# Gated attention with routing: routing and weight steps in other places, silu result in PSUM

**Trace summary.** How to read it: one execution, slowest core, us unless ns; L and a number is a source line. 1 busy time by engine, 2 the same in 40 slices (tenths; PEclk the granted TensorE clock), 3 DMA queues, 4 the chain that set the end, 5 groups by cost and what they waited for, 6 DMA issues and landing times. The chain is left out here.

```text
span 903.7 us, 17510 instructions
## 1 busy us (share of the span) xinstructions
PE 662.1 (73%) x5854; PEld 491.4 (54%) x5854; DVE 563.4 (62%) x1236; ACT 448.4 (50%) x605; POOL 459.7 (51%) x548
## 2 busy tenths in 40 slices
PE   2498898884775999990589889883369129999920
PEld 1244444443674999990235455543259119999910
DVE  4287885763792676661668888664676107667616
ACT  1245565664753777770242332104658207777714
POOL 5632455766643566662324443224477744666630
PEclk9699998997986999996699999986569659999965
DMA  7900000001122133322101000000031122323209
GB/s 209 263 1 0 1 1 24 24 24 35 37 72 71 58 93 91 91 70 62 33 16 45 26 23 0 1 1 1 16 91 49 50 65 60 94 86 93 79 32 270
DMA packets 69214, 53.30 MB, mean 59 GB/s; under 512 B 8656, under 2 KB 62672, under 8 KB 68880
## 3 DMA queue, kind: packets, MB, share of 16 engines
q1 hardware_dynamic: 54064, 29.95, 12.7%
q0 software_dynamic: 9088, 18.70, 6.2%
q10 hardware_dynamic: 5984, 3.61, 1.3%
HBM read 29.47 MB, written 24.87 MB: 60 GB/s over the span
## 5 line engine op out<-in xcount | busy, mean ns | idle before, releaser
L1657 POOL DMA_INDIRECT yt<-ffn_ys,ffn_xg x156 | 158.0, 1013 | 107.9 <-DVE ffn_ys L1800 82.9
L1670 ACT ACTIVATE ffn_hs<-ffn_psH,scal 128x1024 f32<-128x1024 f32 x110 | 122.5, 1114 | 130.9 <-PE ffn_psH L1856 72.3
L1870 PE MATMUL ffn_psY<-W,ffn_hh 128*128 (+1 forms) x1760 | 167.9, 221 | 12.8 <-DVE ffn_hl L1786 12.8
L1786 DVE SCALAR_TENSOR_TENSOR ffn_hl<-ffn_hs,scal,ffn_hh 128x1024 f16<-128x1024 f32 x110 | 141.2, 1283 | 37.9 <-ACT ffn_hh L1676 35.1
L182 POOL DMA_INDIRECT xg<-xs,slots x128 | 136.1, 1063 | 56.4 <-issue 33.3
L1870 PE MATMUL ffn_psY<-W,ffn_hl 128*128 (+1 forms) x880 | 160.1, 221 | 0.0
L1870 PEld LDWEIGHTS ffn_psY<-W,ffn_hh 128*128 128x128 f16 x1760 | 144.8, 99 | 19.9 <-DVE ffn_hl L1786 12.6
L1676 ACT ACTIVATE ffn_hh<-ffn_hs,scal 128x1024 f16<-128x1024 f32 x110 | 126.4, 1149 | 3.6
L1852 PE MATMUL ffn_psH<-ffn_xT,W 128*128 128x256 f16 x936 | 115.2, 273 | 0.0
L1852 PEld LDWEIGHTS ffn_psH<-ffn_xT,W 128*128 x936 | 86.4, 98 | 10.7 <-issue 0.5
L1870 PEld LDWEIGHTS ffn_psY<-W,ffn_hl 128*128 128x128 f16 x880 | 86.9, 99 | 0.0
(11 more groups left out here) (226 smaller groups left out, 1152.7 us busy)
## 6 DMA issues: line engine op xcount, KB each, us to landing
ffn_xg<-xg SPq DMA_DIRECT2D x78, 129.0 KB
staged_w<-in_exp_w SPq DMA_DIRECT2D x16, 256.0 KB, 4.9
rows<-yt SPq DMA_DIRECT2D x16, 256.0 KB, 3.1
fin_rows<-yt SPq DMA_DIRECT2D x16, 256.0 KB, 5.4
yt<-ffn_ys,ffn_xg POOLq DMA_INDIRECT x156
xg<-filler SPq DMA_DIRECT2D x16, 129.0 KB
X<-in_x SPq DMA_DIRECT2D x8, 256.0 KB, 4.5
xg<-xs,slots POOLq DMA_INDIRECT x128, 2.3
```

The source lines that it names most:

```text
L1657: pool.indirect_dma_start(out=yt_d, out_offset=bass.IndirectOffsetOnAxis(ap=xg[:, k % LOADS, t, 2 * D:].bitcast(u32), axis=0), in_=ys[:, k ...
L1670: act.activation(hs[:, i % 2], psH[i % 2][:], ACT.Silu, scale=scal[:, 3:4]).then_inc(silued, 1)
L1786: dve.scalar_tensor_tensor(hl[:, i % RING], hs[:, i % 2], scal[:, 4:5], hh[:, i % RING], ALU.mult, ALU.subtract).then_inc(low, 1)
L1870: last = pe.matmul(psY[i % 2][:, t * D:(t + 1) * D], h[:, i % RING, rows], w, start=(c == 0 and k == 0), stop=(c == FC - 1 and k == 2))
```

**Timings so far.**

| | before |
|---|---|
| median of 3 runs | 905.28 us (904.13 to 905.59) |
| the profiled execution | 905.4 us, span 903.7 us |
| busy: PE, DVE, ACT, POOL | 662.1, 563.4, 448.4, 459.7 us |
| mean granted TensorE clock | 0.876 of full |
| silu, ACT, psH to SBUF (L1670) | 1114 ns each, 110 tiles |
| high half, ACT (L1676) | 1149 ns each |
| low half, DVE (L1786) | 1283 ns each |

**Task.**

```python
def _L0_attn_a_ref(x, ...):            # gated attention, B = 8, L = 512, D = 128, E = 256
    xn = x / jnp.maximum(norm, EPS) * g
    uv = jax.nn.silu(xn @ uv_w.T)
    u, v, base = uv[..., :E], uv[..., E:2 * E], uv[..., 2 * E:]
    base = _rope_seq(base[:, :, None, :] * gamma[None, None] + beta)
    q, k = base[:, :, 0], base[:, :, 1]
    qk = jnp.einsum('bis,bjs->bij', q, k) + w_rel[idx][None]
    kernel = jnp.square(jax.nn.relu(qk / sqrt_s))
    out = u * jnp.einsum('bij,bje->bie', kernel, v)
    return x * res_scale + out @ o_w.T

def _L0_ffn_ref(x, router_w, base_w1, base_w2, exp_w1, exp_w2):   # 8 experts, F = 512, top 2
    base = jax.nn.silu(x @ base_w1) @ base_w2
    probs = jax.nn.softmax(x @ router_w, axis=-1)
    top_w, top_i = jax.lax.top_k(probs, TOP_K)
    ...
    return base + moe_out

x = x + _L0_attn_a_ref(_layernorm(x), ...)
x = x + _L0_ffn_ref(_layernorm(x), ...)
x = x + _L0_attn_b_ref(_layernorm(x), ...)     # window attention
x = x + _L0_ffn_ref(_layernorm(x), ...)
```

**Patch.** In gated attention: the first waits of VectorE for the router's constants and for the rest of the input move into step 0; the reduces for the weight maxima run with several nets in one instruction, behind the rope of steps 0 and 1; the steps that follow from them move one step earlier (a bank of the scores is used in place of a projection bank, and the counts too use a score bank); picks and places of routing stand behind the rope; the high halves of the weights are spread five to a step; half of the low halves run in gated attention instead of the expert stage. In the expert stages: silu writes back to its PSUM bank instead of an SBUF tile, and the next first map into the bank waits for the low half instead of the silu; the last picks and places come at base tiles 3 and 5 instead of 4 and 7.

```diff
...
@@ -49,8 +48,8 @@
 SLOTS = 4
 TINY = 1e-30
 TURN_AT = 2
-ROUTE_AT = 4
-COUNT_AT = 7
+ROUTE_AT = 3
+COUNT_AT = 5
 RW = 2 * D + 2
 REGION = NT * P + TP
 SPARE = NE * REGION
@@ -58,6 +57,9 @@
 UNUSED = EXP_TILES - RESULTS // TP
 FILLERS = NE + UNUSED
 NET_COLS = 2 * F
+FIRST_NETS = 4
+HIGHS_A_BODY = 5
+LOWS_BEFORE, LOWS = 4, 9
 X_SCALE = 1024.0
 W_TOP = 512.0
 HID_SHIFT = 0.125
@@ -353,7 +355,7 @@
         psQK = bank[3:5]
         psAV = bank[5:7]
         psO = bank[0]
-        router = router(bank[7][:], psProj[1])
+        router = router(bank[7][:], psQK[0])
 
         s_first = sem("s_first")
         s_w = sem("s_w")
...
@@ -514,10 +513,13 @@
                 act.wait_ge(gated.sem, gated.at(n, 0))
                 read(n, 0, uT[:, 0], 0)
                 read(n, 1, uT[:, 1], 1)
+                take_highs(n, 0, 1)
                 read(n, 2, v[:, 0:2].rearrange("p t e -> p (t e)"), 0)
+                take_highs(n, 1, 2)
                 read(n, 3, v[:, 2:4].rearrange("p t e -> p (t e)"), 1)
                 if 0 <= n - 2 < routed_chunks:
                     router.copy_logits(act, n - 2)
+                take_highs(n, 2, HIGHS_A_BODY)
                 for j in range(T):
                     act.wait_ge(biased.sem, biased.at(n, j + 1))
                     act.activation(K[:, j], K[:, j], ACT.Relu).then_inc(relued.sem, 1)
@@ -537,9 +539,14 @@
                     silu_base(n + 1, n)
                 if 0 <= n - 1 < routed_chunks:
                     router.copy_turned(act, n - 1)
-                for e in {4: (NE, 0, 1), 5: (2, 3), 6: (4, 5), 7: (6, 7)}.get(n, ()):
-                    act.wait_ge(prep.scaled, 1)
-                    prep.take_high(act, e)
+
+            def take_highs(n, first, end):
+
+                for q in range((n - 4) * HIGHS_A_BODY + first, (n - 4) * HIGHS_A_BODY + end):
+                    if 0 <= q < 2 * NETS:
+                        if q == 0:
+                            act.wait_ge(prep.scaled, 1)
+                        prep.take_high(act, q)
 
             copy_T(0)
             silu_base(0, None)
@@ -610,12 +617,18 @@
                 if n + 1 < NSTEP:
                     norm(n + 1)
                 if n + 2 < NSTEP:
+                    if n == 0:
+                        dve.wait_ge(prep.x_rest, 16 * (BATCH - 2))
                     take_stats(n + 2)
-                if n >= 3 and n % 2:
-                    router.pick(dve, own, (n - 3) // 2, 0)
-                if n >= 4 and n % 2 == 0:
-                    router.place(dve, own, (n - 4) // 2)
-                prepare_weights(n)
+                if last_step:
+                    for q in range(LOWS_BEFORE, LOWS):
+                        prep.take_low(dve, q)
+                if n in (0, 2):
+                    prep.share_largest(dve, n > 0, psQK[1], ident)
+                if n == 1:
+                    prep.find_router_scales(dve, psQK[1])
+                if n == 3:
+                    prep.find_scales(dve, psQK[1])
                 dve.wait_ge(mixed.sem, mixed.at(n, 1))
                 dve.wait_ge(proj_read.sem, proj_read.at(n, 2))
                 for e in range(2):
@@ -625,11 +638,26 @@
                     router.take_low(dve, n - 1)
                 if not last_step:
                     rope(n + 1, n)
+                if n == 0:
+                    dve.wait_ge(prep.weights, 16 * (2 * NETS))
+                    prep.find_largest(dve, range(0, FIRST_NETS))
+                    dve.wait_ge(prep.consts, 1)
+                    router.start(dve, own)
                 if n == 1:
                     prep.take_router_low(dve)
-                if n >= 3 and n % 2:
-                    router.pick(dve, own, (n - 3) // 2, 1)
+                    prep.find_largest(dve, range(FIRST_NETS, NETS))
+                    prep.find_largest_all(dve)
+                if n >= 3 and n % 2 and not last_step:
+                    pick(n)
+                if n >= 4 and n % 2 == 0:
+                    router.place(dve, own, (n - 4) // 2)
+                for q in {4: range(0, 2), 6: range(2, LOWS_BEFORE)}.get(n, ()):
+                    prep.take_low(dve, q)
                 own.clear()
+
+            def pick(n):
+                router.pick(dve, own, (n - 3) // 2, 0)
+                router.pick(dve, own, (n - 3) // 2, 1)
 
             dve.wait_ge(prep.x_first, 16 * 2)
             take_stats(0)
@@ -646,33 +674,13 @@
             own.clear()
             rope(0, None)
             own.clear()
-            dve.wait_ge(prep.x_rest, 16 * (BATCH - 2))
             prep.find_router_largest(dve)
-            dve.wait_ge(prep.consts, 1)
-            router.start(dve, own)
-            own.clear()
-
-            def prepare_weights(n):
-
-                if n < 3:
-                    dve.wait_ge(prep.weights, 16 * (2 * NETS))
-                    for i in range(SPLITS):
-                        prep.find_largest(dve, n * SPLITS + i)
-                if n == 2:
-                    prep.find_largest_all(dve)
-                if n in (0, 3):
-                    prep.share_largest(dve, n > 0, psProj[1])
-                if n == 1:
-                    prep.find_router_scales(dve, psProj[1])
-                if n == 4:
-                    prep.find_scales(dve, psProj[1])
 
             steps(dve, body)
             add_output(NSTEP - 1)
             dve.wait_ge(layer_done.sem, layer_done.at(NSTEP - 1, 1))
             router.take_stats(dve, own, NSTEP - 1)
-            prep.take_low(dve, NE, 0)
-            prep.take_low(dve, NE, 1)
+            pick(NSTEP - 1)
             router.place(dve, own, PAIRS - 2)
 
         @block.tensor
@@ -697,10 +705,6 @@
             def body(n, last_step):
                 pe.wait_ge(proj_read.sem, proj_read.at(n, 0))
                 for e in range(2):
-                    if e and n >= 5 and n % 2:
-                        pe.wait_ge(sems["placed"], (n - 5) // 2 + 1)
-                    if e and n in (1, 2, 4, 5):
-                        pe.wait_ge(prep.shared, {1: 1, 2: 2, 4: 3, 5: 4}[n])
                     pe.matmul(psProj[e][:], uvw[:, e * P:(e + 1) * P], xnT[:], start=True, stop=True).then_inc(projected.sem, 1)
                 for h in range(2):
                     pe.wait_ge(proj_read.sem, proj_read.at(n, h + 1))
@@ -718,16 +722,23 @@
                         pe.wait_ge(biased.sem, biased.at(n, j - 1))
                     else:
                         pe.wait_ge(biased.sem, biased.at(n, 0))
+                    if j == 0 and n >= 5 and n % 2:
+                        pe.wait_ge(sems["placed"], (n - 5) // 2 + 1)
+                    if j == 1 and 1 <= n <= 4:
+                        pe.wait_ge(prep.shared, n)
                     pe.matmul(psQK[j % 2][:], qk[:, 1, j * P:(j + 1) * P], qk[:, 0], start=True,
                               stop=True).then_inc(scored.sem, 1)
                 pe.wait_ge(proj_read.sem, proj_read.at(n, 4))
-                if n in (0, 3):
-                    prep.turn_largest(pe, n > 0, psProj[1])
-                if n in (1, 4):
-                    prep.spread_largest(pe, n > 1, psProj[1])
-                if n >= 4 and n % 2 == 0:
-                    router.count(pe, (n - 4) // 2)
                 for j in range(T):
+                    if j == 2 and n < 4:
+                        pe.wait_ge(biased.sem, biased.at(n, 4))
+                        if n in (0, 2):
+                            prep.turn_largest(pe, n > 0, psQK[1], ident)
+                        else:
+                            prep.spread_largest(pe, n > 1, psQK[1])
+                    if j == 2 and n >= 4 and n % 2 == 0:
+                        pe.wait_ge(biased.sem, biased.at(n, 3))
+                        router.count(pe, (n - 4) // 2)
                     if j == 3 and not last_step:
                         turn(n + 1)
                     pe.wait_ge(squared.sem, squared.at(n, j + 1))
@@ -753,6 +764,7 @@
             pe.wait_ge(s_w, 16 * 12)
             steps(pe, body)
             router.route(pe, routed_chunks - 1)
+            pe.wait_ge(biased.sem, biased.at(NSTEP - 1, 3))
             router.count(pe, PAIRS - 2)
 
 
@@ -1199,10 +1211,10 @@
         x, X, win, exp_w1, exp_w2 = (self.env[k] for k in ("x", "X", "win", "exp_w1", "exp_w2"))
         for c in range(BATCH):
             if c == 2:
+                sp.dma_start(self.env["staged_wr"][:], self.env["router_w"]).then_inc(self.router_loaded, 16)
                 sp.wait_ge(first_loaded, first_loads)
             sp.dma_start(X[:, c * SEQ:(c + 1) * SEQ].rearrange("p (t d) -> p t d", t=T),
                          x[c].rearrange("(t p) d -> p t d", p=P)).then_inc(self.x_rest if c >= 2 else self.x_first, 16)
-        sp.dma_start(self.env["staged_wr"][:], self.env["router_w"]).then_inc(self.router_loaded, 16)
         for e in range(NETS):
             w1, w2 = (self.env["base_w1"], self.env["base_w2"]) if e == NE else (exp_w1[e], exp_w2[e])
```

(55 more changed lines are left out.)

**Outcome.** The edit saved 2.4% of the run time.

| | before | after |
|---|---|---|
| median | 905.0 us (904.13 to 905.59, 4 runs) | 883.05 us (881.14 to 884.05, 4 runs) |
| ratio | | 0.9756, 95% interval 0.9736 to 0.9776 |
| profiled execution, span | 905.4, 903.7 us | 884.05, 882.3 us |
| mean granted TensorE clock | 0.876 | 0.885 |
| POOL busy | 459.7 us | 440.0 us |

Busy times of TensorE and VectorE are the same within 0.5 us; waits went away, and GpSimd's instructions became shorter. So did two of ScalarE's: the silu takes 1088 instead of 1114 ns and the high half 1113 instead of 1149 ns, and ScalarE's busy time went from 448.4 to 441.7 us.

The account below looks back on a forecast made before the run. Different engines were taken to bound the kernel in turn: TensorE in expert tiles, waits between engines where most of the change acts. -13.5 + 3.5 - 5.5 - 6.5 + 1.5 - 0.5 gave -21, 884 us, taken as 885; 875 to 897 in 8 of 10.

Parts of the forecast that it names:

- Start: Before the first scores: VectorE's wait for router constants moves behind the second rope, -12 us, and -1.5 for slower score matmuls.
- Maxima: First two attention steps: weight-maximum reduces behind the rope, about 4.3 and 5.4 us, delay the next bias, +3.5 us.
- Weight splits: Attention steps four to seven: spreading ScalarE's run of six gives -8 us; GpSimd's later scatter ends the stage, -5.5 in all.
- First expert stage: Wait for the first gather: earlier picks and counts and fewer low halves, -8 us, less 1.5 for slower tile start; -6.5.
- The 1.5 us for the bank that only the low half frees: First expert stage: tiles start up later because only the low half now frees a score bank, 1.5 us lost.
- Second expert stage: Start of the second expert stage: tiles start up later for the bank freed only by the low half, +1.5 us.
- Steady tiles unchanged: Expert tiles after start-up: silu, high and low, about 3.6 us, still just fit between two uses of a bank.
- The feared 0.25 us a tile: Strongest way to slower: the 3.6 us do not fit, 110 tiles each stall TensorE, +27, about 911 us; slower 0.05.
- Picks: Gated attention: routing picks moved off the gate, -0.5 us.

**Why the prediction was right in sum, and where its steps missed.**

The kernel takes 883.05 us (ratio 0.9756), and 885 was forecast. The main cause is that VectorE's wait for constants that only the router needs no longer stands ahead of the first scores: with that wait alone moved, the kernel before took 896.93 us (ratio 0.9909). Three smaller causes stand beside it, the earlier last picks and counts, the spread weight splits and the silu in PSUM. By the spans they are worth 9.5, 6.9, 2.6 and 2.4 us, the first and last put alone into the kernel before, the other two taken alone out of the changed kernel; the change is 21.4 us.

That the sum came out within 2 us is in part luck. The second expert stage gained 5.6 us where a loss of 1.5 was forecast, 7.1 us better. Every other part came out worse: 2.9 us in the first three attention steps, 0.9 at the picks, 1.4 at the splits, 0.3 in the first expert stage, and 1.3 in the rest, for which nothing was forecast.

- **Start: -13.5 forecast, too large.** The step said that VectorE stands for constants that only the router needs, while the first scores are ready. That is so: VectorE's wait of 14.16 us (the forecast speaks of about 12) is gone, the first bias starts at 26.11 instead of 38.33 us, and TensorE no longer runs behind a wait of 11.89 us at half its clock (granted 0.50 from 38 to 44 us before the change, 1.00 from 25 to 37 after it). But moved alone in the kernel before, the wait is worth 10.5 us at step 0's output, about 9.1 from step 1 on and 9.5 at the end. The weight maxima and a norm that took 3.01 instead of 1.11 us were hidden as long as TensorE was late; once it isn't, it waits 3.11 us for the gate behind them.
- **Maxima: +3.5 forecast.** Start and maxima together were to give 10.0 us, and gave 7.1 by the third step's output. How that splits depends on where one cuts: step 0 reaches its output matmuls 14.8 us sooner, as its maxima no longer stand ahead of the gate, and steps 1 and 2 give back 7.7, as they now stand ahead of a bias. The reduces of 4.47 and 5.54 us (4.3 and 5.4 forecast, though the forecast's own 0.6 us a tile makes 4.8 and 6.0) hold TensorE for 3.31 and 4.01 us there. Against the kernel with the start alone moved, the third step's output comes 2.0 us later (89.07 against 87.06), and 0.4 us later in another trace of the same first steps, where TensorE's mean granted clock from 74 to 82 us was 0.79 and not 0.57. With the maxima ahead of the gate the changed kernel waits there for 3.94 and 4.80 us and took 881.25 us (ratio 0.9729, an interval that overlaps that of 0.9756). So the new place of the maxima is neither a clear gain nor a clear loss; what was too large is the term of the start.
- **Weight splits: -8 in the steps, -5.5 in all.** The three steps are 7.8 us shorter, and the stage's end gives 3.7 back, so -4.1. The reason given, that GpSimd's later scatter then ends the stage, holds: with the splits in one run a step again, the steps are 5.5 us longer but the expert stage starts only 2.35 us later, and the kernel takes 886.49 us (ratio 0.9787, an interval that overlaps that of the change). GpSimd now starts the second pair's scatter after 7.58 us of waiting and then has no slack up to the end of the stage, where it had 5.67 us before.
- **First expert stage: -6.5.** Measured -6.2 to its first gather. With the last picks and counts at base tiles 4 and 7 again the kernel took 890.53 us, 6.9 us more by the spans, and TensorE waited 5.90 instead of 1.44 us for the first gather. The 1.5 us for the bank that only the low half frees are not seen as such: with the silu in PSUM alone the stretch is 0.5 us longer, its faster scatter included.
- **Second expert stage: +1.5 forecast, wrong in sign.** The step took the silu in PSUM for a matter of when a bank comes free. TensorE does wait for the low half at the start (1.55 us on the third first map), but that is hidden: the scatter sets the first gather, for which TensorE waits another 29 us. The scatter itself became faster, since VectorE's low half no longer reads two tensors in SBUF: the mean issue went from 1064 to 963 ns, 52 of them, and the stretch is 5.6 us shorter. With the silu in PSUM alone in the kernel before that stretch is 5.4 us shorter; with the silu back in SBUF in the changed kernel, and the bank still held for the low half, it is 4.6 us longer again, and that kernel took 891.06 us. In all the PSUM part alone is worth 0.24% (0.07 to 0.42), as small slips elsewhere take back half.
- **Steady tiles unchanged.** So it is in the expert tiles: from the first to the last issue of a stage's results, 39 tiles take 113.3 us in the first stage against 113.0 before. The feared 0.25 us a tile, which would have given 911 us, did not come. In the base tiles TensorE does wait for the low half at its first maps, but it waited for it before as well, at the second maps. Over the whole kernel, before and after:

```profile
L1870 PE MATMUL ffn_psY<-W,ffn_hh 128*128 (+1 forms) x1760 | 167.9, 221 | 12.8 <-DVE ffn_hl L1786 12.8
```

```profile
L1878 PE MATMUL ffn_psY<-W,ffn_hh 128*128 (+1 forms) x1760 | 167.7, 220 | 1.8 <-DVE ffn_hl L1796 1.8
L1864 PE MATMUL ffn_psH<-xr,W 128*128 128x256 f16 x384 | 55.3, 303 | 20.3 <-DVE ffn_hl L1796 12.0
```

Outside the two stretches up to the first gathers, from the first stage's gather on, the changed kernel loses 1.3 us and the kernel before with the silu in PSUM alone 2.6; which instruction loses it stays open.
- **Picks: -0.5.** Steps 3 and 4 lost 0.4 us instead. The places behind the rope now start the scatter later.

The Trainium skill, page "SBUF — State Buffer", section "Who interferes with whom", says that a VectorE instruction with two SBUF inputs contends with a GpSimd instruction that reads SBUF. These traces agree for an indirect DMA's issue, with 1.87 and 1.80 us beside the low half from SBUF and 0.96 beside the one with its first input in PSUM. The prediction left this out, and so had the second expert stage wrong.

**What to carry to other kernels.**

Look for the first wait of an engine that names a producer whose result the next consumers don't need: it stalls everything behind it in that engine's order, and moving it is worth its whole length only if what then becomes next isn't late too; here 9.5 us were left of 13.5. Before work is moved out of a wait, look for the wait that it makes in its new place: the same reduces held TensorE for 8.7 us ahead of the gate and for 7.3 behind the rope, and neither place was clearly faster. Before a difference of 2 us in a trace is put down to an edit, look at a trace of a kernel that is the same up to that point: here two traces of the same instructions parted by 1.6 us, with a mean granted clock of 0.57 and 0.79 over 8 us. Where GpSimd's indirect issues set when a stage begins, count what VectorE reads beside them, as moving one of its two SBUF inputs to PSUM gave 5 us in a stretch in which the VectorE instruction itself stayed at 1283 ns.

**What the runs showed of the hardware.**

- An indirect DMA issue on GpSimd takes 0.96 us, and up to 1.88 us in the second expert stage, when VectorE runs an instruction with two fp32/fp16 SBUF inputs of 1024 elements beside it; with the fp32 one in PSUM it stays at 0.95 to 0.98 us. The issues that store the results shortened as well, from a mean of 1013 to 957 ns, off the path. VectorE itself takes 1283 ns in either case, and ScalarE's silu takes 1114 ns into SBUF and 1088 into PSUM.
- VectorE's norm with one SBUF input and scalars (four instructions) took 1.11 us in the kernel before, with GpSimd idle, and 3.01 us beside GpSimd's constants with the start alone moved. In the changed kernel the same four took 1.11 us beside the constants, and the four behind them 2.59 instead of 0.88 us.
- After 11.89 us without work TensorE ran the same four score matmuls in 3.78 instead of 1.88 us; its granted clock was 0.50 then. Around a wait of 4.01 us its mean granted clock over 8 us (74 to 82) was 0.57 in the changed kernel and 0.79 in the one with the silu back in SBUF, with the same instructions up to there.
